# Attention kernel: the fresh values as four 32-row products, outputs in one bank per head, scores in three banks

## The chip, the cores and the metric

The kernel runs on one core of one Trainium2 chip. The metric is the device time of one execution in microseconds (us). The core has five engines that run their own instruction streams and meet only at semaphores: TensorE (PE; its weight loads are listed apart as PEld), VectorE (DVE), ScalarE (ACT), GpSimd (POOL) and SyncE (SP), which here only issues DMA transfers. Matrix products land in PSUM, which has 8 banks of 512 fp32 values for each of 128 partitions.

## The reference, cut to what matters

Inputs are 32 sequences of 32 tokens with 512 features (B, S, HID). One layer of attention over a paged cache, with its output projection, is added to the input, and then a small matrix for each sequence (chosen by `condition`) mixes the tokens.

```python
q = rope(rmsnorm(x @ Wq.T, q_norm_w), pos)     # 32 heads of 128
k = rope(rmsnorm(x @ Wk.T, k_norm_w), pos)     # 8 key heads of 128
v = x @ Wv.T                                   # 8 value heads of 128
k_all = concat([k_cache[block_table], k])      # 512 cached + 32 fresh keys
v_all = concat([v_cache[block_table], v])
scores = q k_all / sqrt(128), cached keys beyond cache_seqlens masked
o = softmax(scores) @ v_all
x = x + o @ Wo.T
x = x + einsum('bct,bcd->bdt', x, weights[condition])
```

Four query heads share one key head, so for one sequence and one key head there are 4 x 32 = 128 query rows. The part that the change touches is the share of the 32 fresh values in `probs @ v_all`.

## The kernel before, in words

Three parts follow each other. `project` (to about 330 us of the profile) computes q, k and v, `attend` (to about 953 us) does the attention, and `finish` does the projection with Wo and the mixing.

`attend` works through 256 units, one for each sequence and key head: 8 units are a batch (one sequence), and 4 units are a quad. Each engine runs a function `step(u)` over the units in order. The loop body holds 16 units, and an engine works on several units at different stages in one step. The order inside a step is the order in the code; nothing plans it at run time. An engine waits at a semaphore for a count, and everything behind that wait in its stream waits too.

One PE step u (L671 to L718) issues, in this order:

- the scores of unit u: two halves of 272 keys, each with three products (high and low parts of q and k), L684 to L686. Unit u writes two banks, `SP_[u % 2]`. It waits for `max_done`, that is for DVE to have read the scores of unit u-2 (L678);
- the transposes of the probabilities of unit u-3 (four of 128x128, L693). For the last unit of a quad there is a fifth one for the fresh probabilities of the quad: `prob_fresh` holds 32 fresh keys of each of 4 heads side by side, so that its transpose has head i in rows 32i to 32i+31 (L698);
- the cached values of unit u-4, four products of 128x128 in fp32 with the stationary `v_raw` (L710). Head 0 of a quad first waits for `o_evac` of the quad before the last (L706), since `outT` has two buffers (one bank each), one for a quad, four heads in a bank. At the first unit of a batch PE also waits for the gathered rows of `v_raw` (L704);
- after head 3 of a quad, the fresh values (L717): four products over all 128 rows. The stationary `v_fresh[:, par, k, i, :]` has the values of head i in rows 32i to 32i+31 and zeros elsewhere, and the moving operand is all of `pT_fresh`. The zeros are set once by a memset on POOL at the start (L448), for which SP waits ahead of its first load of fresh values (L344).

One ACT step (L724 to L761): copy of transposed probabilities of unit u-3 out of PSUM (L729), at a quad's end the copy of the fresh ones (L733), exponential of unit u (L739), scaling of the probabilities of unit u-1 (L746), and at a quad's end, last, the copy of the quad's outputs out of `outT` (L757 and L759 for the first quad of a batch, L761 for the second), which counts `o_evac`.

One DVE step: the low part of k of unit u (L850), for unit u-2 the masked scores with their maximum (L865, counts `max_done`), the reciprocal of unit u-3's sum (L874), the bias of unit u-2 (L878), and once a quad each the high and low part of q (L832, L837).

One POOL step: the high part of k (L773), gathers of the next batch's value rows (L165, an indirect DMA, four in a batch, the last one in step 4 of a batch), and in step 3 of each quad the scaled fresh probabilities (L790). SP loads key pages, fresh queries, keys and values (L176, L177, L184, L640) and stores outputs (L644).

Of the kernel before, what the change touches and what calls it, by code (L numbers as in the profile page):

```python
# [13 lines left out]
P = 128  # L14
# [104 lines left out]
class Shared(Scope):  # L119
# [3 lines left out]
    def __init__(self, nc):  # L123
        super().__init__(nc)
        sb, sem = self.sb, self.sem
        self.ident = sb("ident", [P, P])
        self.q_scale = sb("q_scale", [P, UNITS])
        self.q_nscale = sb("q_nscale", [P, UNITS])
        self.table = sb("table", [1, B * NPP], I32)
        self.page_i = sb("page_i", [P, B * VCH], I32)  # L130
        self.slot_of_p = sb("slot_of_p", [P, 1])
        self.v_row = sb("v_row", [P, B * VCH], I32)
        self.row_now = sb("row_now", [P, 2, VCH], I32)
        self.seq_i = sb("seq_i", [P, B], I32)
        self.key = sb("key", [P, CACHED])
        self.q_rs = sb("q_rs", [P, TILES, HQ])
        self.q_raw = sb("q_raw", [P, 2, HK * P])
        self.v_fresh = sb("v_fresh", [P, 2, HK // QUAD, QUAD, D])
        self.k_raw = sb("k_raw", [P, 2, PLACES, HK * PSIZE])
        self.v_raw = sb("v_raw", [P, 2, VCH, HK * D])  # L140
        self.o_raw = sb("o_raw", [P, 2, B, R * S])
        self.wo_raw = sb("wo_raw", [P, 2, R, HID])
        self.attn_in, self.rows_done, self.row_set = sem("attn_in"), sem("rows_done"), sem("row_set")
        self.vf_zero = sem("vf_zero")
        self.k_in = [sem("k_in0"), sem("k_in1")]
        self.v_in = [sem("v_in0"), sem("v_in1")]
        self.q_in = [sem("q_in0"), sem("q_in1")]
        self.vf_in = [sem("vf_in0"), sem("vf_in1")]
        self.kqv_sent = [sem(f"kqv_sent{i}") for i in range(4)]
        self.o_sent = [sem("o_sent0"), sem("o_sent1")]  # L150
        self.o_in = [sem("o_in0"), sem("o_in1")]
        self.wo_in = [sem("wo_in0"), sem("wo_in1")]
# [27 lines left out]
def load_fresh_v(nc, sh, v_f, par, b):  # L180

    src = v_f[bass.ds(b, 1)].rearrange("o s (k i d) -> s i (o k) d", i=QUAD, d=D)
    for i in range(QUAD):
        nc.sync.dma_start(sh.v_fresh[i * S:(i + 1) * S, par, :, i, :], src[:, i, :, :]).then_inc(sh.vf_in[par], 16)  # L184

# [5 lines left out]
def project(nc, sh, xT, w_all, seq_tile, seq, inv_freq, sidx, q_w, k_w, pages, page_of_chunk, kT, v_c, iota, ident_d, kq_f, v_f):  # L191
# [3 lines left out]
    with s.ctx:  # L195
# [84 lines left out]
        def _(sp):  # L280
# [34 lines left out]
            def step(u):  # L315
# [25 lines left out]
                if v.static() and v.n() == NU - TILES + 3:  # L341

                    sp.wait_ge(out_sent[0], 16 * ((NU - TILES) // 4 + 1))
                    sp.wait_ge(sh.vf_zero, 1)  # L344
                    for b in range(2):
# [100 lines left out]
        def _(pool):  # L446
            nc.gpsimd.memset(minus_half[:, :], -0.5).then_inc(const_set, 1)
            nc.gpsimd.memset(sh.v_fresh[:, :, :, :, :], 0.0).then_inc(sh.vf_zero, 1)  # L448
            pool.wait_ge(const_set, 1)
# [118 lines left out]
def attend(nc, sh, late, kT, v_c, kq_f, v_f, o_f, woT):  # L568
# [3 lines left out]
    with s.ctx:  # L572
# [20 lines left out]
        o_out = late.o_out  # L593
        SP_ = [s.ps(f"scores{i}", [P, 2, 512]) for i in range(2)]
        TPa = s.ps("probsT", [P, 512])
        TPf = s.ps("freshT", [P, 512])
        OP = s.ps("outT", [P, 2, QUAD * P])

# [71 lines left out]
        def _(pe):  # L670
            def step(u):  # L671
                if u.within(UNITS):
# [4 lines left out]
                    wait(pe, khi_done, u.n(1))  # L677
                    wait(pe, max_done, u.n(-1))  # L678
                    cols = slice(head(u) * P, (head(u) + 1) * P)
                    hi, lo = q_hi[:, quad2(u), cols], q_lo[:, quad2(u), cols]  # L680
                    for half in range(2):
                        ks = slice(half * HALF, (half + 1) * HALF)
                        out = SP_[p2][:, half, 0:HALF]
                        nc.tensor.matmul(out, hi, k_hi[:, p4, ks], start=True, stop=False)  # L684
# [4 lines left out]
                if v.within(UNITS):  # L689
# [5 lines left out]
                    if head(v) == QUAD - 1:  # L695
                        wait(pe, pf_done, v.quad(1))
                        wait(pe, fresh_evac, v.quad())
                        nc.tensor.transpose(TPf[:, 0:P], prob_fresh[:, :], ident[:, :]).then_inc(ptf_done, 1)  # L698
                w = u.back(4)
                if w.within(UNITS):  # L700
# [4 lines left out]
                    if head(w) == 0:  # L705
                        wait(pe, o_evac, w.quad(-1))  # L706
                    wait(pe, pt_evac, w.n(1))
                    out = OP[:, g2, head(w) * P:(head(w) + 1) * P]
                    for c in range(4):
                        mm = nc.tensor.matmul(out, v_raw[:, par, c, hd], pT[:, w.slot(2), c * P:(c + 1) * P], start=(head(w) == 0 and c == 0), stop=False, skip_group_check=True)  # L710
                    mm.then_inc(pv_done, 1)
                    if head(w) == QUAD - 1:
                        if h == QUAD - 1:
                            wait(pe, vf_in[par], trips(w) * FRESH_IN)
                        wait(pe, fresh_evac, w.quad(1))
                        for i in range(QUAD):
                            mm = nc.tensor.matmul(OP[:, g2, i * P:(i + 1) * P], v_fresh[:, par, h // QUAD, i, :], pT_fresh[:, g2, :], start=False, stop=True, skip_group_check=True)  # L717
                        mm.then_inc(quad_done, 1)  # L718
# [4 lines left out]
        def _(act):  # L723
            def step(u):  # L724
                v = u.back(3)
                if v.within(UNITS):
# [3 lines left out]
                    if head(v) == QUAD - 1:  # L730
                        wait(act, ptf_done, v.quad(1))
                        wait(act, quad_done, v.quad(-1))
                        nc.scalar.copy(pT_fresh[:, quad2(v), :], TPf[:, 0:P]).then_inc(fresh_evac, 1)  # L733
                if u.within(UNITS):
                    if head(u) == 0:
# [5 lines left out]
                                         accum_out=total[:, u.slot(NS):u.slot(NS) + 1]).then_inc(exp_done, 1)  # L741
                x = u.back(1)
                if x.within(UNITS):
                    part = prob[:, quad2(x), head(x), 0:CACHED]
                    wait(act, rec_done, x.n(1))
                    nc.scalar.activation(part, part, ACT.Copy, scale=rtotal[:, quad2(x), head(x):head(x) + 1]).then_inc(pn_done, 1)  # L746
                w = u.back(4)
                if w.within(UNITS) and head(w) == QUAD - 1:
# [6 lines left out]
                    if h == QUAD - 1:  # L755
                        dst = sh.o_raw[:, 0:KEPT, bass.ds(batch(w), 1), :].rearrange("p h o c -> p h (o c)")
                        nc.scalar.copy(dst, OP[:, g2, 0:KEPT * P].rearrange("p (h c) -> p h c", c=P))  # L757
                        wait(act, o_sent[1 - par], trips(w, par) * 16)
                        nc.scalar.copy(o_out[:, 0:(QUAD - KEPT) * P], OP[:, g2, KEPT * P:]).then_inc(o_evac, 1)  # L759
                    else:  # L760
                        nc.scalar.copy(o_out[:, (QUAD - KEPT) * P:], OP[:, g2, :]).then_inc(o_evac, 1)  # L761

# [33 lines left out]
        def _(dve):  # L796
# [42 lines left out]
            def step(u):  # L839
# [16 lines left out]
                if v.within(UNITS):  # L856
                    par, h, p4 = (v.j // HK) % 2, v.j % HK, v.slot(NS)
                    if h == 0:
# [5 lines left out]
                    waits(dve, dve_passed, masked + [(s_done, v.n(1)), (exp_done, v.n(-1))])  # L864
                    nc.vector.tensor_tensor_reduce(score[:, v.slot(2), :].rearrange("p (a c) -> p a c", a=2), SP_[v.slot(2)][:, :, 0:HALF],  # L865
                                                   mask[:, :].rearrange("p (a c) -> p a c", a=2), 1.0, -3e38, ALU.add, ALU.max,
# [190 lines left out]
```

## Time and profile before

| | |
|---|---|
| time, median of 3 runs | 1139.36 us (1137.86 to 1139.52) |
| the profiled execution | 1142.14 us, span 1140.2 us |
| PE busy | 1099.0 us (96%), 7440 instructions |
| PEld busy | 999.2 us (88%) |
| DVE busy | 889.4 us (78%) |
| ACT busy | 726.0 us (64%) |
| POOL busy | 632.7 us (55%) |
| DMA | 238.20 MB, mean 209 GB/s |

The profile is of one execution. Its span is from the first to the last instruction; what lies around the span is in the execution's own time. Busy time of PE counts overlapping matmuls once, and the end of a matmul is modelled, so that the start of one to the start of the next says more than a duration. An fp32 product of 128x128 shows as two matmuls with a weight load each, a transpose as one. "Idle before" is the time that the engine had nothing running ahead of a row, with what released it.

### The profile page before, as it was taken

How to read it: one execution, taken by the hardware profiler on the slowest of the kernel's cores; microseconds unless marked ns; L12 is line 12 of the kernel's file. 1: busy time of each engine (PE TensorE's matmuls, PEld its weight loads, DVE VectorE, ACT ScalarE, POOL GpSimd, SP SyncE). 2: the span in 40 equal slices, each digit the busy share in tenths (PEclk: the TensorE clock that was granted, in tenths of full speed). 3: DMA queues.
4: the chain of work that ended last, by engine and by line, in shares of the span. 5: the costliest groups of instructions: out<-in, count | busy, mean ns of one | idle time of the engine just before them, and what ended most of it. 6: DMA issues, size and time to landing. Idle time of an engine off the chain costs nothing. (4 is left out here: it accounts for less than half of the span.)

```text
span 1140.2 us, 27530 instructions
## 1 busy us (share of the span) xinstructions
PE 1099.0 (96%) x7440; PEld 999.2 (88%) x7440; DVE 889.4 (78%) x2018; ACT 726.0 (64%) x1497; POOL 632.7 (55%) x727
## 2 busy tenths in 40 slices
PE   7989999999959999999999999999999999999998
PEld 5867788888849999999999999999999998888885
DVE  6289998888878888888888888888888885455545
ACT  4344555555538999999999999999999893000000
POOL 0177999888966666666666666666666560000000
PEclk9999999999978999999999999999999999999999
DMA  6555333333265878787878787888788852653521
GB/s 235 210 175 166 121 121 120 118 116 120 81 193 193 301 262 305 262 306 268 297 264 296 257 299 264 293 276 305 261 301 270 285 184 90 175 161 110 158 63 74
DMA packets 197562, 238.20 MB, mean 209 GB/s; under 512 B 18323, under 2 KB 162195, under 8 KB 196116
## 3 DMA queue, kind: packets, MB, share of 16 engines
q1 hardware_dynamic: 177554, 170.51, 45.8%
q0 software_dynamic: 18432, 67.12, 17.0%
q10 hardware_dynamic: 1538, 0.13, 0.1%
q8 instruction: 16, 0.26, 0.1%
q14 instruction: 22, 0.18, 0.0%
HBM read 197.84 MB, written 39.85 MB: 208 GB/s over the span
## 5 line engine op out<-in xcount | busy, mean ns | idle before, releaser
L710 PE MATMUL outT<-pT,v_raw 128*128 128x128 f32 x2048 | 272.3, 276 | 5.6 <-DMA v_raw<-in_v_c,row_now 5.5
L710 PEld LDWEIGHTS outT<-pT,v_raw 128*128 128x128 f32 x2048 | 248.7, 192 | 9.8 <-DMA v_raw<-in_v_c,row_now 9.6
L739 ACT ACTIVATE prob<-score,nbias,q_scale 128x544 f32<-128x544 f32 x256 | 215.8, 843 | 57.2 <-DVE nbias L878 55.0
L865 DVE CUSTOM_DVE_ANT_0 score<-scores,mask 128x544 f32<-128x544 f32 x256 | 184.6, 721 | 69.4 <-PE scores L686 54.4
L773 POOL TENSOR_SCALAR k_hi<-k_raw 128x544 fp32r<-128x544 f32 x256 | 197.7, 781 | 40.5 <-PE scores L686 27.4
L850 DVE TENSOR_TENSOR k_lo<-k_raw,k_hi 128x544 fp32r<-128x544 f32 x256 | 198.6, 776 | 5.3 <-POOL k_hi L773 3.0
L746 ACT ACTIVATE prob<-prob,rtotal 128x512 f32<-128x512 f32 x256 | 181.6, 709 | 0.0
L684 PE MATMUL scores<-k_hi,q_hi 128*128 128x272 f32 x512 | 170.3, 333 | 9.6 <-DVE q_lo L837 4.7
L165 POOL DMA_INDIRECT v_raw<-in_v_c,row_now x128 | 148.7, 1161 | 41.8 <-issue 28.7
L461 POOL TENSOR_TENSOR o_raw<-o_raw,v_raw 128x256 f32<-128x256 f32 x160 | 142.5, 911 | 27.4 <-ACT o_raw L419 26.8
L693 PE MATMUL probsT<-ident,prob 128*128 128x128 f32 x1024 | 154.1, 273 | 0.7 <-ACT pT L729 0.4
L377 PE MATMUL QP<-w_hi,x_hi 128*128 128x512 f32 x368 | 151.6, 412 | 1.0 <-DVE w_lo L538 1.0
L729 ACT COPY pT<-probsT 128x512 f32<-128x512 f32 x256 | 146.4, 572 | 6.1 <-PE probsT L693 4.9
L686 PE MATMUL scores<-k_hi,q_lo 128*128 128x272 f32 x512 | 149.2, 291 | 0.0
L685 PE MATMUL scores<-k_lo,q_hi 128*128 128x272 f32 x512 | 148.9, 291 | 0.0
L379 PE MATMUL QP<-w_hi,x_lo 128*128 128x512 f32 x368 | 145.0, 394 | 0.0
L378 PE MATMUL QP<-w_lo,x_hi 128*128 128x512 f32 x368 | 144.2, 392 | 0.0
L416 ACT ACTIVATE o_raw<-QP 128x512 f32<-128x512 f32 x80 | 47.9, 599 | 121.5 <-PE QP L379 121.5
L693 PEld LDWEIGHTS probsT<-ident,prob 128*128 128x128 f32 x1024 | 122.0, 141 | 1.4 <-ACT prob L746 0.6
L684 PEld LDWEIGHTS scores<-k_hi,q_hi 128*128 128x128 f32 x512 | 98.6, 192 | 10.9 <-DVE q_lo L837 5.1
L685 PEld LDWEIGHTS scores<-k_lo,q_hi 128*128 128x128 f32 x512 | 98.8, 193 | 0.0
L686 PEld LDWEIGHTS scores<-k_hi,q_lo 128*128 128x128 f32 x512 | 97.7, 191 | 0.0
(106 smaller groups left out, 1933.9 us busy)
## 6 DMA issues: line engine op xcount, KB each, us to landing
k_raw<-in_kT SPq DMA_DIRECT2D x512, 128.0 KB
kq_fresh<-o_raw SPq DMA_DIRECT2D x80, 256.0 KB, 2.3
q_raw<-kq_fresh SPq DMA_DIRECT2D x32, 512.0 KB, 4.5
heads_out<-o_out SPq DMA_DIRECT2D x32, 384.0 KB, 3.8
o_raw<-heads_out SPq DMA_DIRECT2D x6, 2048.0 KB, 9.5
wo_raw<-in_w_all SPq DMA_DIRECT2D x11, 1024.0 KB, 5.5
wo_raw<-in_woT SPq DMA_DIRECT2D x8, 1024.0 KB, 11.5
v_fresh_all<-o_raw SPq DMA_DIRECT2D x16, 256.0 KB, 2.3
```

The source lines that it names most:

```text
L165: nc.gpsimd.indirect_dma_start(sh.v_raw[:, par, c, :], None, v_c, bass.IndirectOffsetOnAxis(sh.row_now[:, par, c:c + 1], 0), bounds_check= ...
L377: nc.tensor.matmul(bank[:, :], x_hi[:, k, cols], w_hi[:, slot, k, :], start=(k == 0), stop=False)
L684: nc.tensor.matmul(out, hi, k_hi[:, p4, ks], start=True, stop=False)
L685: nc.tensor.matmul(out, hi, k_lo[:, p4, ks], start=False, stop=False)
L686: mm = nc.tensor.matmul(out, lo, k_hi[:, p4, ks], start=False, stop=True)
L693: tr = nc.tensor.transpose(TPa[:, c * P:(c + 1) * P], prob[:, quad2(v), head(v), c * P:(c + 1) * P], ident[:, :])
L710: mm = nc.tensor.matmul(out, v_raw[:, par, c, hd], pT[:, w.slot(2), c * P:(c + 1) * P], start=(head(w) == 0 and c == 0), stop=False, skip_ ...
L739: nc.scalar.activation(prob[:, quad2(u), head(u), :], score[:, u.slot(2), :], ACT.Exp, bias=nbias[:, u.slot(NS):u.slot(NS) + 1], scale=q_s ...
L746: nc.scalar.activation(part, part, ACT.Copy, scale=rtotal[:, quad2(x), head(x):head(x) + 1]).then_inc(pn_done, 1)
L773: nc.gpsimd.tensor_scalar(k_hi[:, p4, :].rearrange("p (n c) -> p n c", c=PSIZE), k_raw[:, par, :, h * PSIZE:(h + 1) * PSIZE], 1.0, 1.0, AL ...
L850: nc.vector.tensor_tensor(k_lo[:, p4, :].rearrange("p (n c) -> p n c", c=PSIZE), k_raw[:, par, :, h * PSIZE:(h + 1) * PSIZE], k_hi[:, p4, ...
L865: nc.vector.tensor_tensor_reduce(score[:, v.slot(2), :].rearrange("p (a c) -> p a c", a=2), SP_[v.slot(2)][:, :, 0:HALF], mask[:, :].rearr ...
```

## The change

The stationary operand of a fresh product becomes the 32 rows that are not zero, and the moving operand the same 32 rows of `pT_fresh`; the four products use the four row quarters of the array. Each head of a quad gets an output bank of its own, four banks in all, and `outT` has one buffer instead of two. `freshT` moves into unused columns of the fourth of these banks. The scores have three banks: even units use banks 0 and 1, odd units banks 1 and 2. Each unit does the half in its own bank first, and then waits until DVE has read the scores of unit u-1 before it does the half in the shared bank 1. Waits follow the banks: head 0 of a quad waits for `o_evac` of the quad just before, and `fresh_evac` is awaited ahead of head 3's cached values rather than ahead of the fresh products. ACT does the copy out of `outT` ahead of the scaling of unit u-1 instead of behind it. The memset and its semaphore go.

```diff
-        self.v_fresh = sb("v_fresh", [P, 2, HK // QUAD, QUAD, D])
+        self.v_fresh = sb("v_fresh", [P, 2, HK // QUAD, D])
...
-        nc.sync.dma_start(sh.v_fresh[i * S:(i + 1) * S, par, :, i, :], src[:, i, :, :]).then_inc(sh.vf_in[par], 16)
+        nc.sync.dma_start(sh.v_fresh[i * S:(i + 1) * S, par, :, :], src[:, i, :, :]).then_inc(sh.vf_in[par], 16)
...
-                    sp.wait_ge(sh.vf_zero, 1)
...
-            nc.gpsimd.memset(sh.v_fresh[:, :, :, :, :], 0.0).then_inc(sh.vf_zero, 1)
...
-        SP_ = [s.ps(f"scores{i}", [P, 2, 512]) for i in range(2)]
+        SP_ = s.ps("scores", [P, 3, 512])
         TPa = s.ps("probsT", [P, 512])
-        TPf = s.ps("freshT", [P, 512])
-        OP = s.ps("outT", [P, 2, QUAD * P])
+        OP = s.ps("outT", [P, QUAD, 512])
+        TPf = OP[:, QUAD - 1, P:2 * P]
...
-                    wait(pe, max_done, u.n(-1))
...
-                    for half in range(2):
+                    for shared in (False, True):
+                        wait(pe, max_done, u.n(0 if shared else -1))
+                        half = 1 - p2 if shared else p2
                         ks = slice(half * HALF, (half + 1) * HALF)
-                        out = SP_[p2][:, half, 0:HALF]
+                        out = SP_[:, p2 + half, 0:HALF]
...
                     if head(w) == 0:
-                        wait(pe, o_evac, w.quad(-1))
+                        wait(pe, o_evac, w.quad())
+                    if head(w) == QUAD - 1:
+                        wait(pe, fresh_evac, w.quad(1))
                     wait(pe, pt_evac, w.n(1))
-                    out = OP[:, g2, head(w) * P:(head(w) + 1) * P]
+                    out = OP[:, head(w), 0:P]
...
-                        wait(pe, fresh_evac, w.quad(1))
                         for i in range(QUAD):
-                            mm = nc.tensor.matmul(OP[:, g2, i * P:(i + 1) * P], v_fresh[:, par, h // QUAD, i, :], pT_fresh[:, g2, :], start=False, stop=True, skip_group_check=True)
+                            rows = slice(i * S, (i + 1) * S)
+                            mm = nc.tensor.matmul(OP[:, i, 0:P], v_fresh[rows, par, h // QUAD, :], pT_fresh[rows, g2, :], start=False, stop=True)
                         mm.then_inc(quad_done, 1)
...
+                w = u.back(4)
+                if w.within(UNITS) and head(w) == QUAD - 1:
+                    par, h, g2 = (w.j // HK) % 2, w.j % HK, quad2(w)
+                    wait(act, quad_done, w.quad(1))
...
+                    if h == QUAD - 1:
+                        dst = sh.o_raw[:, 0:KEPT, bass.ds(batch(w), 1), :].rearrange("p h o c -> p h (o c)")
+                        nc.scalar.copy(dst, OP[:, 0:KEPT, 0:P])
+                        wait(act, o_sent[1 - par], trips(w, par) * 16)
+                        nc.scalar.copy(o_out[:, 0:(QUAD - KEPT) * P].rearrange("p (h c) -> p h c", c=P), OP[:, KEPT:, 0:P]).then_inc(o_evac, 1)
+                    else:
+                        nc.scalar.copy(o_out[:, (QUAD - KEPT) * P:].rearrange("p (h c) -> p h c", c=P), OP[:, :, 0:P]).then_inc(o_evac, 1)
                 x = u.back(1)
                 if x.within(UNITS):
                     part = prob[:, quad2(x), head(x), 0:CACHED]
                     wait(act, rec_done, x.n(1))
                     nc.scalar.activation(part, part, ACT.Copy, scale=rtotal[:, quad2(x), head(x):head(x) + 1]).then_inc(pn_done, 1)
-                w = u.back(4)
...
```

## Rows read from the trace of the kernel before

**Rows 1.** Stages: window, length, busy us per engine (instructions), PE clock, DMA share, GB/s.
```profile
0.00:285.00 285.00, 267.41 (x1268) 216.73 (x1269) 228.98 (x359) 144.83 (x268) 204.77 (x212) 0.99 0.47 150
...
600.00:700.00 100.00, 98.47 (x845) 97.33 (x844) 84.85 (x234) 91.08 (x194) 62.93 (x78) 1.00 0.83 280
...
980.00:1141.00 161.00, 156.75 (x673) 125.63 (x671) 81.85 (x120) 0.00 (x0) 0.00 (x0) 1.00 0.38 112
```

**Rows 2.** Groups by line, 500 to 900 us: count, busy us, mean ns, idle before.
```profile
L710 PE MATMUL outT<-pT,v_raw 128*128 128x128 f32 x1341 | 178.7, 276 | 3.7 <-DMA v_raw<-in_v_c,row_now 3.7
...
L717 PE MATMUL outT<-pT_fresh,v_fresh 128*128 128x128 f32 x336 | 44.4, 275 | 0.0
L717 PEld LDWEIGHTS outT<-pT_fresh,v_fresh 128*128 128x128 f32 x336 | 40.9, 192 | 0.0
```

**Rows 3.** PE in order of time: start us, length us, line, tiles, count merged.
```profile
600.13 0.37 PE L684 MATMUL scores<-k_hi,q_hi 128*128 128x272 f32 x1
...
600.96 0.60 PE L693 MATMUL probsT<-ident,prob 128*128 128x128 f32 x4
601.40 1.06 PE L710 MATMUL outT<-pT,v_raw 128*128 128x128 f32 x8
602.29 1.06 PE L717 MATMUL outT<-pT_fresh,v_fresh 128*128 128x128 f32 x8
603.11 0.37 PE L684 MATMUL scores<-k_hi,q_hi 128*128 128x272 f32 x1
...
604.38 1.06 PE L710 MATMUL outT<-pT,v_raw 128*128 128x128 f32 x8
605.20 0.37 PE L684 MATMUL scores<-k_hi,q_hi 128*128 128x272 f32 x1
...
607.28 0.38 PE L684 MATMUL scores<-k_hi,q_hi 128*128 128x272 f32 x1
...
607.74 0.29 PE L684 MATMUL scores<-k_hi,q_hi 128*128 128x272 f32 x1
```

**Rows 4.** Waits of the whole run: in total us, times, longest us.
```profile
PEld outT L710 <- DMA v_raw<-in_v_c,row_now: 9.6, 17, 1.3
```

**Rows 5.** PE in order of time at the start of the next batch.
```profile
613.29 0.60 PE L693 MATMUL probsT<-ident,prob 128*128 128x128 f32 x4
614.24 1.16 PE L710 MATMUL outT<-pT,v_raw 128*128 128x128 f32 x8 [0.35 <-DMA v_raw<-in_v_c,row_now]
615.16 0.37 PE L684 MATMUL scores<-k_hi,q_hi 128*128 128x272 f32 x1
```

**Rows 6.** POOL in order of time, to the last gather for that batch.
```profile
605.36 0.86 POOL L790 TENSOR_TENSOR prob_fresh<-prob,rtotal 128x128 f32<-128x128 f32 x1 [2.06 <-DVE rtotal L874]
606.20 1.11 POOL L773 TENSOR_SCALAR k_hi<-k_raw 128x544 fp32r<-128x544 f32 x1
607.48 1.12 POOL L165 DMA_INDIRECT v_raw<-in_v_c,row_now  x1 [0.17 <-issue]
```

**Rows 7.** ACT in order of time around the copy of a quad's outputs.
```profile
603.27 0.19 ACT L739 ACTIVATION_READ_ACCUMULATOR prob<-score,nbias,q_scale 128x1 f32 x1
603.36 0.71 ACT L746 ACTIVATE prob<-prob,rtotal 128x512 f32<-128x512 f32 x1
603.97 0.35 ACT L757 COPY o_raw<-outT 128x256 f32 x1
604.23 0.37 ACT L759 COPY o_out<-outT 128x256 f32<-128x256 f32 x1
```

**Rows 8.** DVE in order of time: the reading of scores and the reciprocal.
```profile
604.29 0.73 DVE L865 CUSTOM_DVE_ANT_0 score<-scores,mask 128x544 f32<-128x544 f32 x1 [0.53 <-PE scores L686]
...
604.94 0.16 DVE L874 RECIPROCAL rtotal<-total 128x1 f32<-128x1 f32 x1
...
606.73 0.71 DVE L865 CUSTOM_DVE_ANT_0 score<-scores,mask 128x544 f32<-128x544 f32 x1
607.37 0.08 DVE L865 DVE_READ_ACCUMULATOR2_ANT top_s<- 128x1 f32 x1
```

More of the change, by code:

```diff
@@ L143, in __init__ @@
         self.attn_in, self.rows_done, self.row_set = sem("attn_in"), sem("rows_done"), sem("row_set")
-        self.vf_zero = sem("vf_zero")
         self.k_in = [sem("k_in0"), sem("k_in1")]
@@ L697, in step @@
                         wait(pe, fresh_evac, v.quad())
-                        nc.tensor.transpose(TPf[:, 0:P], prob_fresh[:, :], ident[:, :]).then_inc(ptf_done, 1)
+                        nc.tensor.transpose(TPf, prob_fresh[:, :], ident[:, :]).then_inc(ptf_done, 1)
                 w = u.back(4)
@@ L705, in step @@
                     if head(w) == 0:
-                        wait(pe, o_evac, w.quad(-1))
+                        wait(pe, o_evac, w.quad())
+                    if head(w) == QUAD - 1:
+                        wait(pe, fresh_evac, w.quad(1))
                     wait(pe, pt_evac, w.n(1))
-                    out = OP[:, g2, head(w) * P:(head(w) + 1) * P]
+                    out = OP[:, head(w), 0:P]
                     for c in range(4):
-                        mm = nc.tensor.matmul(out, v_raw[:, par, c, hd], pT[:, w.slot(2), c * P:(c + 1) * P], start=(head(w) == 0 and c == 0), stop=False, skip_group_check=True)
+                        mm = nc.tensor.matmul(out, v_raw[:, par, c, hd], pT[:, w.slot(2), c * P:(c + 1) * P], start=(c == 0), stop=False)
                     mm.then_inc(pv_done, 1)
@@ L732, in step @@
                         wait(act, quad_done, v.quad(-1))
-                        nc.scalar.copy(pT_fresh[:, quad2(v), :], TPf[:, 0:P]).then_inc(fresh_evac, 1)
+                        nc.scalar.copy(pT_fresh[:, quad2(v), :], TPf).then_inc(fresh_evac, 1)
                 if u.within(UNITS):
@@ L741, in step @@
                                          accum_out=total[:, u.slot(NS):u.slot(NS) + 1]).then_inc(exp_done, 1)
[L742 to L746, printed above, removed]
                 w = u.back(4)
@@ L756, in step @@
                         dst = sh.o_raw[:, 0:KEPT, bass.ds(batch(w), 1), :].rearrange("p h o c -> p h (o c)")
-                        nc.scalar.copy(dst, OP[:, g2, 0:KEPT * P].rearrange("p (h c) -> p h c", c=P))
+                        nc.scalar.copy(dst, OP[:, 0:KEPT, 0:P])
                         wait(act, o_sent[1 - par], trips(w, par) * 16)
-                        nc.scalar.copy(o_out[:, 0:(QUAD - KEPT) * P], OP[:, g2, KEPT * P:]).then_inc(o_evac, 1)
+                        nc.scalar.copy(o_out[:, 0:(QUAD - KEPT) * P].rearrange("p (h c) -> p h c", c=P), OP[:, KEPT:, 0:P]).then_inc(o_evac, 1)
                     else:
-                        nc.scalar.copy(o_out[:, (QUAD - KEPT) * P:], OP[:, g2, :]).then_inc(o_evac, 1)
+                        nc.scalar.copy(o_out[:, (QUAD - KEPT) * P:].rearrange("p (h c) -> p h c", c=P), OP[:, :, 0:P]).then_inc(o_evac, 1)
+                x = u.back(1)
+                if x.within(UNITS):
+                    part = prob[:, quad2(x), head(x), 0:CACHED]
+                    wait(act, rec_done, x.n(1))
+                    nc.scalar.activation(part, part, ACT.Copy, scale=rtotal[:, quad2(x), head(x):head(x) + 1]).then_inc(pn_done, 1)
             run(act, step, 4)
@@ L864, in step @@
                     waits(dve, dve_passed, masked + [(s_done, v.n(1)), (exp_done, v.n(-1))])
-                    nc.vector.tensor_tensor_reduce(score[:, v.slot(2), :].rearrange("p (a c) -> p a c", a=2), SP_[v.slot(2)][:, :, 0:HALF],
+                    nc.vector.tensor_tensor_reduce(score[:, v.slot(2), :].rearrange("p (a c) -> p a c", a=2), SP_[:, v.slot(2):v.slot(2) + 2, 0:HALF],
                                                    mask[:, :].rearrange("p (a c) -> p a c", a=2), 1.0, -3e38, ALU.add, ALU.max,
```

## The prediction

> **What bounds the kernel now.** I read the stages first. From 285 to 330 us the first part runs out, and until about 953 us the attention works with TensorE 98 to 99% busy at the full granted clock, ScalarE 91%, VectorE 85%, GpSimd 63% and DMA at 0.83 of its time [rows 1]. The reader is to see there that PE is the fullest engine, that its weight loads are just as full (97%), and that ScalarE has only 9% to give. The stages before and after are not touched: `project` loses one memset on an engine that is idle at that point, `finish` loses nothing.
>
> Then the groups of 500 to 900 us: PE idles only ahead of the cached values of a batch's first unit, for the gathered rows [rows 2]. So time taken from PE in this stage is time gained, as long as nothing else comes last, and time added to PE is time lost. The fresh products are 336 matmuls with 336 loads in 42 quads: 8 matmuls and 8 loads a quad.
>
> Then the order of time on PE. A step with the fresh products lasts from 600.13 to 603.11, 2.98 us; the next one without them to 605.20, 2.09 us [rows 3]. So the fresh products cost 0.89 us a quad, which is 8 x 0.111 us. The cached values, eight such matmuls, take the same 0.89 us (601.40 to 602.29). A matmul itself is listed with 0.275 us and a load with 0.192 us [rows 2]: they overlap with their neighbours, and 0.111 us is the pace.
>
> Last the waits. In the whole run the loads of L710 stood 9.6 us in 17 of the 32 batches for the gather [rows 4]. In one of them the transposes start at 613.29. The usual step from there to the cached values is 0.44 us (600.96 to 601.40) [rows 3], so PE was ready at 613.73 and started at 614.24 [rows 5]. The last gather for that batch was issued at 607.48, 6.25 us before PE was ready and 6.76 us before it started [rows 6]. Back from the gather: the high part of k, `prob_fresh`, the reciprocal on DVE at 604.94, behind a reading of scores at 604.29 that waited for PE [rows 6, 8]. Those are the scores of the step that starts at 603.11, right behind a fresh group [rows 3]. So from 603.11 to 614.24 two paths run side by side, PE's own (with the other fresh group of the batch in it) and that of the last gather, and they are equal to half a microsecond.
>
> **The change part by part.**
>
> *Fresh products, the stream.* Before: 0.89 us a quad. After, there are still 8 matmuls and 8 loads, each of 128 columns, over 32 rows. Upper bound: nothing overlaps and the pace stays at 0.111 us, 0.89 us. Lower bound: all four products side by side, the two matmuls of one product in turn, 2 x 0.111 = 0.22 us. Between lies what the order of issue suggests: the two matmuls of a product use the same rows and follow each other, and the first of the next product may start with the second of this one, which leaves 5 paces, 0.56 us. The rows can't separate the ends: with loads as full as matmuls [rows 1], the pace can be that of the loads (then 0.89) or of the matmuls (then 0.56). I take the middle of these two, 0.72 us.
>
> The Trainium skill ("TensorE: Matmul & The Clock Gate", section "LDWEIGHTS (loading the stationary operand)") says that the load of 32 rows takes as long as that of 128, since the columns count. By it alone the stream would stay at the 0.89 us above; the trace of before, with whole-array loads only, can't test it.
>
> *Fresh products, the two switches.* No instruction of the kernel before works on a part of the rows, so no row has the price of going from 128 rows to 32 and back. Lower bound: nothing. The nearest seen change of operand kind, from the fp32 values to the scores, costs nothing (eight matmuls and then the scores in 0.82 us, 604.38 to 605.20) [rows 3]. Upper bound: PE starts from empty. Then the matmul before must end, which is 0.275 - 0.111 = 0.165 us after its pace, and the first one behind is slower: a start after a wait has 1.16 us for eight instead of 1.06, and the scores follow after 0.92 instead of 0.82 us [rows 3, 5]: 0.10 us. Together 0.27 us a switch. With the weight load exposed too (0.192 us) it is 0.46. I take the end of the running matmul alone, 0.165 us a switch, 0.33 us a quad, because a product in a row quarter and one over all rows use the same cells in different ways and the loads can go ahead.
>
> The Trainium skill ("TensorEngine Tiling (Array Packing)", section "Tiling Modes") says that changing the tiling mode drains TensorE. By that rule the two switches a quad are the 0.33 us above or more; without it a quad would be 0.33 us shorter. The trace shows no change of mode.
>
> So a quad's fresh products take 0.72 + 0.33 = 1.05 us instead of 0.89: +0.16 us, over 64 quads +10.2 us on PE.
>
> *What the gather gives back.* Of the two fresh groups of a batch one lies beside the gather's path. Where PE waits for the gather today, the longer group only fills the wait: 17 x 0.16 = -2.7 us [rows 4].
>
> *One output buffer.* Head 0 of the next quad must wait until ACT has read all four banks. ACT's copy now stands behind the exponential: at 603.36, when that ends, instead of 603.97. It lasts from 603.97 to 604.60, 0.63 us, so it would end at 603.99; the last fresh matmul ends at 602.29 + 1.06 = 603.35, so the copy hardly waits [rows 3, 7]. PE wants the banks at 604.38 [rows 3]: 0.39 us to spare. With a fresh group 0.16 us longer both sides move together. Cost 0. If the cover goes (a fresh group shorter by over 0.39 us), the wait is the excess. What the copy is moved past is the scaling of unit u-1, later by 0.6 us, to about 604.6; the transposes that need it come two PE steps on, after 607.28 - 1.3 = 606.0 [rows 3]. The copy of `pT` behind it keeps its place, since ACT has the same work. SP's store of the outputs only starts earlier.
>
> *Three score banks.* The second half of unit u waits until DVE has read unit u-1. The tightest step: DVE reads until 607.37 + 0.08 = 607.45, PE starts that half at 607.74, 0.29 us to spare; in the step before, DVE is through at 605.02 and PE starts at 605.20 + 0.46 = 605.66 [rows 3, 8]. A load starts some 0.2 us before its matmul, so the tight step can lose a little. It comes about once a quad (the step in which DVE also splits q): at the 0.10 us of a restart at most 64 x 0.10 = 6.4 us, at least 0. I take 1.5 us, nearer to 0 because 0.29 is more than a load.
>
> *No cost.* `fresh_evac` is awaited one group of cached values earlier, but ACT makes that copy a whole step ahead. `freshT` in another bank, no `vf_zero`, and the same four DMA issues of fresh values with the same bytes: 0, hidden behind PE in every case.
>
> Sum: 10.2 - 2.7 + 1.5 = +9.0 us. The profiled execution had 1142.1 us (span 1140.2), which becomes 1151.1 us. The median of the runs is 2.8 us below that execution: **1148.4 us**.
>
> **The rivals.**
>
> *Overlap without a price at the switches (faster).* The loads go ahead, no draining: 0.56 us instead of 0.89, -0.33 us a quad. For it: the change of operand kind that the trace has is free [rows 3]. Against: a whole-row and a quarter-row product can't be in the same cells. It would not gain 64 times: the path of the gather keeps its length, so that in the batches that wait today one group in two gives nothing. 32 x 0.33 = 10.6, plus up to 15 x 0.33 = 5 in the batches that don't wait, less 1.5: about -10 us, 1129 us. With all four side by side (0.22 us) 32 x 0.67 = 21.4: 1120 us; there the banks come 0.28 us late after each quad and the gather takes the same time away. It decides from a switch price under 0.165 us with matmuls that overlap.
>
> The Trainium skill's page on TensorE (section "Part 3: Packing small matmuls — row/col tiling") has matmuls in different row groups start about 4 ns apart and gives 3.07 times for four of 32 rows by 512. With that the stream would be an estimate of 0.89 / 3.07 = 0.29 us. It would bring this rival near its far end.
>
> *No difference.* Either the overlap pays the switches just so (0.56 + 0.33 = 0.89 us), or the products run one behind the other without any switch price, so that the change does nothing on PE. Then +1.5 us and the small change of the waits: 1140 us.
>
> *No overlap and dear switches.* 0.89 + 2 x 0.27 = 1.42 us, +0.53 us a quad, 34 us; all of the 9.6 us of waits for the gather is filled; +1.5: +26 us, 1165 us. For it: loads at 97%. Against: it needs the worse end of both unknowns.
>
> **How the numbers follow.** My forecast (PE slower by 0.05 to 0.35 us a quad, 1142 to 1158 us) gets 0.40, the faster rival 0.33, no difference 0.14, dear switches 0.13. This kernel's runs can tell 0.2% (2.3 us) from no change. Faster: 0.33. Same: 0.14 and a sliver of the forecast's lower edge, 0.15. Slower: 0.52. The range for 8 in 10 goes from 1126 us, which takes most of the faster rival without its far end, to 1166 us.
>
> **What would show it.** The step that holds the fresh products, in PE's order of time: 3.14 us if I am right, 2.65 or less by the faster rival, 3.5 by the dear switches; a gap or a longer first matmul at L717 and at the scores behind it would show the two switches. The waits for the gather: fewer than 17 if PE got slower, 25 or more if it got faster. A new wait of PE at L710 for ACT, or at L684 for DVE, of more than a few us in total would show the smaller banks as the cause. My prediction is wrong if the fresh group is shorter than 0.85 us from the first of its matmuls to the scores, whatever the waits do.

## The result, and the profile after

| | |
|---|---|
| changed kernel, median of 5 runs | 1131.99 us (1131.03 to 1134.51) |
| the one before, beside it | 1139.36 us |
| ratio | 0.9941, 95% interval 0.9924 to 0.9958 |
| profiled execution | span 1132.4 us (before 1140.2) |

The change makes the kernel 7.4 us faster; I forecast 9 us slower. The time lies in the range (1126 to 1166), close to the rival "overlap without a price at the switches" (1129), but not for that rival's reasons: its fresh group had more time in the products and none in the switches.

The order of time on PE, the changed kernel, to be held against [rows 3] (L712 are the cached values, L719 the fresh ones):

```profile
600.63 0.37 PE L684 MATMUL scores<-k_hi,q_hi 128*128 128x272 f32 x1
...
601.90 1.06 PE L712 MATMUL outT<-pT,v_raw 128*128 128x128 f32 x8
602.89 0.50 PE L719 MATMUL outT<-pT_fresh,v_fresh 32*128 32x128 f32 x8
603.32 0.39 PE L684 MATMUL scores<-k_hi,q_hi 128*128 128x272 f32 x1
603.55 0.29 PE L685 MATMUL scores<-k_lo,q_hi 128*128 128x272 f32 x1
...
604.18 0.60 PE L693 MATMUL probsT<-ident,prob 128*128 128x128 f32 x4
604.76 1.16 PE L712 MATMUL outT<-pT,v_raw 128*128 128x128 f32 x8
605.68 0.37 PE L684 MATMUL scores<-k_hi,q_hi 128*128 128x272 f32 x1
```

The eight matmuls of the fresh group take 0.43 us up to the scores instead of 0.82. The eight of the cached values ahead of them take 0.99 us instead of 0.89; this goes with the row quarters, since it is 0.99 us in e2 and e3 too and 0.89 us in e1, which has whole rows in the new banks. The step lasts 2.69 us instead of 2.98: 0.29 us less a quad, so a fresh group costs 0.60 us, not 0.89. But the next step has grown from 2.09 to 2.36 us: the cached values start 0.58 us after the transposes instead of 0.44, and, behind this wait, the scores follow after 0.92 us instead of 0.81.

The weight loads show the two switches as well. First the kernel before, then the changed one, around the same groups:

```profile
602.18 0.97 PEld L717 LDWEIGHTS outT<-pT_fresh,v_fresh 128*128 128x128 f32 x8
603.08 0.19 PEld L684 LDWEIGHTS scores<-k_hi,q_hi 128*128 128x128 f32 x1
```

```profile
602.89 0.31 PEld L719 LDWEIGHTS outT<-pT_fresh,v_fresh 32*128 32x128 f32 x8
603.32 0.19 PEld L684 LDWEIGHTS scores<-k_hi,q_hi 128*128 128x128 f32 x1
```

Before, the first load of the group starts 0.11 us ahead of its matmul (602.29) and that of the scores 0.03 us ahead (603.11). After, both start with their matmul (602.89 and 603.32). No load goes ahead over a switch.

Who PE waited for between 500 and 890 us (total us, times, longest):

```profile
PEld outT L712 <- DMA v_raw<-in_v_c,row_now: 5.8, 9, 1.1
...
PEld outT L712 <- ACT o_out L756: 3.0, 13, 0.3
...
PEld scores L684 <- DVE top_s L867: 0.2, 1, 0.2
```

and over the whole run, against [rows 4]:

```profile
PEld outT L712 <- DMA v_raw<-in_v_c,row_now: 13.2, 16, 2.2
```

The wait for ScalarE's copy of the outputs (L756) is new. That for DVE's reading of the scores hardly exists in this stretch. Over the whole run the waits for the gather are as many as before (16 against 17), and longer.

A batch is best measured on POOL, which sets the row numbers once a batch, when PE has finished a fresh group. First the kernel before, then the changed one, each in batches without a wait for the gather:

```profile
747.23 0.19 POOL L171 COPY row_now<-v_row 128x4 int32 x1 [2.97 <-PE outT L717]
765.92 0.19 POOL L171 COPY row_now<-v_row 128x4 int32 x1 [2.96 <-PE outT L717]
784.61 0.18 POOL L171 COPY row_now<-v_row 128x4 int32 x1 [2.97 <-PE outT L717]
```

```profile
594.52 0.43 POOL L170 COPY row_now<-v_row 128x4 int32 x1 [2.62 <-PE outT L719]
...
612.92 0.48 POOL L170 COPY row_now<-v_row 128x4 int32 x1 [2.78 <-PE outT L719]
...
631.37 0.42 POOL L170 COPY row_now<-v_row 128x4 int32 x1 [2.74 <-PE outT L719]
```

That is 18.69 us before and 18.43 after. Two fresh groups give 0.58 us; the long step after one of them, 2.36 against 2.09 us, takes 0.27 back, and 0.02 us more goes to the slower first score matmul after the other (0.23 us to the next instead of 0.21). What is left is 0.29 us, and 0.26 us was measured. Times 32 batches that is 8.5 us, of which the longer waits for the gather take a little. The mean over all 30 intervals on POOL goes from 19.16 to 18.88 us.

So of 64 x 0.29 = 18.6 us that PE gained, 7.4 arrived. The experiments ask what the gain is made of, and what took the other 11 us.

### The profile page after: what moved, and what is told of

It reads as the page before. It is cut to its first block and busy times, and to the rows that moved or that the text cites. A ratio compares the mean times of both kernels' runs of the same rounds, so it can differ in the third digit from the quotient of the medians.

```text
span 1132.4 us, 27561 instructions
## 1 busy us (share of the span) xinstructions
PE 1085.9 (96%) x7440; PEld 967.4 (85%) x7440; DVE 884.7 (78%) x2018; ACT 724.1 (64%) x1497; POOL 635.2 (56%) x726
## 5 line engine op out<-in xcount | busy, mean ns | idle before, releaser
L712 PE MATMUL outT<-pT,v_raw 128*128 128x128 f32 x2048 | 274.9, 277 | 9.9 <-DMA v_raw<-in_v_c,row_now 9.4
L712 PEld LDWEIGHTS outT<-pT,v_raw 128*128 128x128 f32 x2048 | 249.2, 192 | 17.4 <-DMA v_raw<-in_v_c,row_now 13.2
L763 ACT ACTIVATE prob<-prob,rtotal 128x512 f32<-128x512 f32 x256 | 182.7, 714 | 0.0
L164 POOL DMA_INDIRECT v_raw<-in_v_c,row_now x128 | 147.9, 1155 | 41.6 <-issue 30.5
```

Of the source, the lines that this page charges most:

```text
L164: nc.gpsimd.indirect_dma_start(sh.v_raw[:, par, c, :], None, v_c, bass.IndirectOffsetOnAxis(sh.row_now[:, par, c:c + 1], 0), bounds_check= ...
```

## The experiments

Twelve kernels ran. Each ratio is to the kernel before on the same chip.

**e1: whole rows in the new banks.**

```diff
-                            rows = slice(i * S, (i + 1) * S)
-                            mm = nc.tensor.matmul(OP[:, i, 0:P], v_fresh[rows, par, h // QUAD, :], pT_fresh[rows, g2, :], start=False, stop=True)
+                            mm = nc.tensor.matmul(OP[:, i, 0:P], v_fresh[:, par, h // QUAD, i, :], pT_fresh[:, g2, :], start=False, stop=True)
```

> The changed kernel with one thing undone: the fresh products run over all 128 rows again (zero-padded values, set by the memset), while the four output banks, the three score banks and the earlier copy on ScalarE stay. Theory A (the gain is the overlap of the row quarters; the smaller banks cost something): the group goes back from 0.43 to 0.82 us or more up to the next scores, the step from 2.69 to about 2.98 us, ScalarE is in time for the next quad, and the kernel is at or above the one before: 1139 to 1144 us. Rival B (the gain comes from the rearranged banks and the earlier copy, not from the quarters): it stays near the changed kernel, 1130 to 1134 us.

Measured: 1139.29 us, ratio 1.0001 (0.9987 to 1.0015). Rival B is out: without the quarters nothing is gained. And the banks, the waits and the new order on ScalarE together cost nothing as long as PE is at its old pace.

**e2: all four products in one quarter.**

```diff
-                            rows = slice(i * S, (i + 1) * S)
+                            rows = slice(0, S)
```

> The changed kernel with all four 32-row products on rows 0 to 31, so that three of the four heads get the first head's fresh values and probabilities; instruction count, sizes and banks stay. Theory A (products overlap because they stand in different quarters): eight matmuls one behind the other, 8 x 0.111 = 0.89 us from first to the scores, plus the 0.10 us at the entry: steps of 3.1 us, 1148 to 1158 us. Rival C (a product over 32 rows is shorter by itself, wherever it stands): the group keeps its 0.43 us and the time its 1132 us.

Measured: 1159.26 us, ratio 1.0169 (1.0139 to 1.0199). In PE's order of time:

```profile
600.04 1.15 PE L719 MATMUL outT<-pT_fresh,v_fresh 32*128 32x128 f32 x8
601.12 0.39 PE L684 MATMUL scores<-k_hi,q_hi 128*128 128x272 f32 x1
```

The same eight matmuls take 1.08 us up to the scores in one quarter and 0.43 us in four. Rival C is out: 32 rows are not faster by themselves. They are not slower either. The cached values ahead take 0.99 us here too and would take 0.81 us with the scores right behind, so the group costs 0.99 + 1.08 - 0.81 = 1.26 us. That is the 0.89 us of eight matmuls at the pace of whole rows, and 0.37 us besides. The whole gain is that different quarters run side by side. Theory A held in kind; the 1159 us lie just above its range (1148 to 1158), since it had priced only the entry into the quarter.

**e3: the group twice.**

```diff
-                        for i in range(QUAD):
+                        for i, last in [(n % QUAD, n >= QUAD) for n in range(2 * QUAD)]:
```

> The changed kernel with the group of four 32-row products issued twice in each quad, so that the fresh share is added twice. It separates the stream from the two switches. Theory A: of the 0.53 us between the cached values' end and the scores, 0.10 is the price of entry and 0.43 the stream, so the second group adds 0.40 to 0.45 us a quad: the step goes from 2.69 to 3.1 us, up to +27 us less what the waits give back, 1146 to 1158 us. Rival D (the stream itself is nearly free, 0.22 us, and the rest is the draining at both ends): +0.2 us a quad, 1136 to 1143 us.

Measured: 1139.0 us, ratio 0.9989 (0.9973 to 1.0006), some 6 us above the changed kernel.

```profile
610.62 0.73 PE L719 MATMUL outT<-pT_fresh,v_fresh 32*128 32x128 f32 x16
611.28 0.39 PE L684 MATMUL scores<-k_hi,q_hi 128*128 128x272 f32 x1
```

Sixteen matmuls take 0.66 us, so the second group adds 0.23 us, two paces of 0.111: all four products run side by side, and rival D is right about the stream. (Ten of the 41 groups between 500 and 890 us took 0.79 to 0.85 us instead, one in each pass of the loop of 16 units; the loads for the scores came some 0.25 us late there, and the profile names nothing that they waited for.) What is left of a group's 0.60 us, 0.37 us, is the price of the two switches, the same as in e2. My expectation (theory A) had taken the 0.43 us for the stream; it was wrong in that. The 6 us are less than 64 x 0.23 = 14.7 us, because the longer group fills waits: between 500 and 890 us none for ScalarE's copy is left, and those for the gather are 2.3 us instead of 5.8.

**e4 and e5: earlier gathers, in the changed kernel and in the one before.**

```diff
-GATHER_AT = (1, 3, 5, 6)
+GATHER_AT = (1, 3, 4, 5)
```

> The changed kernel with the last two of the four gathers of a batch issued one unit earlier (steps 1, 3, 4, 5 instead of 1, 3, 5, 6). Theory A: PE stood 13.2 us (loads) for the gather, in 16 batches; that goes, and 8 to 14 us of the lost gain come back: 1118 to 1125 us. Rival E (the gather's DMA is bound by the queues, so that an earlier issue lands no earlier, or POOL's high part of k comes late instead): 1130 to 1134 us or slower.

> The kernel before with the last two of the four gathers of a batch issued one unit earlier, as in e4 for the changed kernel. It asks whether the waits for the gather cost the kernel before what they show. Theory F (an undisturbed batch lasts 18.70 us there and the waits of 9.6 us come on top): its batches all go to 18.7 us, 1130 to 1134 us, as fast as the changed kernel. Rival G (the earlier gathers disturb VectorE and ScalarE by as much, as the 18.72 us of every batch of e4 against 18.43 us of an undisturbed one of the changed kernel suggest): 1136 to 1141 us.

Measured: e4 1132.83 us, ratio 0.9939 (0.9918 to 0.9959); e5 1139.68 us, ratio 1.0001 (0.9993 to 1.001). No wait for the gather is left in either, and neither is faster: theories A and F are out, and the times are those of rivals E and G. What comes instead is regular. POOL's batch mark in e4:

```profile
590.79 0.35 POOL L170 COPY row_now<-v_row 128x4 int32 x1 [3.31 <-PE outT L719]
609.54 0.45 POOL L170 COPY row_now<-v_row 128x4 int32 x1 [3.31 <-PE outT L719]
628.26 0.35 POOL L170 COPY row_now<-v_row 128x4 int32 x1 [3.31 <-PE outT L719]
```

Between 500 and 890 us every batch lasts 18.69 to 18.75 us. In e5 it is 18.97 to 19.07 us, but for one of 18.72, and PE's wait moved to the transposes:

```profile
PEld probsT L693 <- issue: 6.3, 19, 0.4
...
PE probsT L693 <- ACT pT L729: 1.8, 10, 0.2
```

This wait comes once a batch. VectorE's rows of e5 tell two kinds of batches apart, which alternate:

```profile
601.51 0.66 POOL L773 TENSOR_SCALAR k_hi<-k_raw 128x544 fp32r<-128x544 f32 x1
601.54 0.91 DVE L832 CAST q_hi<-q_raw 128x512 fp32r<-128x512 f32 x1
...
620.83 0.41 DVE L832 CAST q_hi<-q_raw 128x512 fp32r<-128x512 f32 x1
621.03 0.71 POOL L773 TENSOR_SCALAR k_hi<-k_raw 128x544 fp32r<-128x544 f32 x1
621.17 1.15 DVE L850 TENSOR_TENSOR k_lo<-k_raw,k_hi 128x544 fp32r<-128x544 f32 x1
```

In the one kind VectorE's split of q takes 0.91 us instead of 0.41 to 0.43, in the other the split of k behind it 1.15 us instead of 0.73, each time beside GpSimd's high part of k. VectorE's next split of k then begins 12.04 us after POOL's mark in the batches of 18.97 us and 12.12 us in those of 19.05, but 11.79 us in the one of 18.72: a batch is longer by as much as VectorE is late. So moving a gather moved POOL's other work as well, and made VectorE's slower. This fits every batch of e5 between 400 and 880 us, but it was not tested by itself.

**e6: only the three score banks, in the kernel before.**

```diff
-                    wait(pe, max_done, u.n(-1))
...
-                    for half in range(2):
+                    for shared in (False, True):
+                        wait(pe, max_done, u.n(0 if shared else -1))
+                        half = 1 - p2 if shared else p2
```

> The kernel before with three score banks instead of four, and the wait for VectorE's reading of the unit just before ahead of the shared half; outputs, fresh products and the order on ScalarE stay. Theory A (VectorE is 0.29 us or more ahead of that wait in every step): within 1.5 us of the kernel before, 1138 to 1141 us. Rival H (the loads of the shared half can't be fetched ahead past the wait, so that each unit pays up to 0.1 us): 1145 us or more.

Measured: 1138.96 us, ratio 0.9994 (0.9982 to 1.0005). Rival H is out; the fourth score bank was not needed.

**e7: ScalarE's copy behind the scaling again.** The block with L754 to L758 of the changed kernel moves behind the scaling (L763), nothing else.

> The changed kernel with ScalarE's copy of the outputs behind the scaling of the probabilities again, as before; everything else stays. Theory A (with one output buffer PE waits for this copy): the copy starts 0.6 us later, PE's head 0 waits 0.7 to 0.8 us instead of 0.15 in every quad whose start is not covered by the gather, 18.9 to 19.3 us a batch: 1140 to 1155 us, so that the rearranged copy is what makes the change a gain. Rival J (the chains over ScalarE and VectorE shift with it and absorb most): 1133 to 1138 us.

Measured: 1156.91 us, ratio 1.0147 (1.0125 to 1.0168). Between 500 and 890 us:

```profile
PEld outT L712 <- ACT o_out L761: 12.3, 20, 0.6
...
PE outT L712 <- issue: 7.9, 17, 0.5
```

A batch lasts 19.46 to 19.53 us. With one output buffer the copy stands on PE's path, and its place on ScalarE is worth some 24 us. Rival J is out; theory A had the cause, with a range (1140 to 1155) that was too low.

**e8: the copy counted in halves.** Head 0 waits for the first two banks, head 2 for the others.

```diff
-                        wait(pe, o_evac, w.quad())
+                        wait(pe, o_half, w.quad())
+                    if head(w) == 2:
+                        wait(pe, o_evac, w.quad())
```

> The changed kernel with the copy of a quad's outputs counted in two halves: head 0 of the next quad waits only for banks 0 and 1, head 2 for banks 2 and 3; in the second quad of a batch the copy is made in two pieces of 256 for that. Theory A (the one output buffer costs 0.15 us and a restart of 0.10 us in one quad of two, and hides the gather's path): an undisturbed batch goes from 18.43 to about 18.2 us, but waits for the gather grow, together 1126 to 1131 us. Rival I (ScalarE, 92 to 94% busy, is what binds, and the extra piece of 0.1 us makes it later): 1132 us or slower.

Measured: 1131.38 us, ratio 0.9926 (0.9904 to 0.9948), no difference from the changed kernel that these runs can tell. But underneath two things moved against each other, as theory A had it (its 1126 to 1131 us end just short of the time). The shortest batches went from 18.40 to 18.14 us: the wait for ScalarE and the slower start behind it are gone, 0.26 us. And the waits for the gather between 500 and 890 us nearly doubled:

```profile
PEld outT L714 <- DMA v_raw<-in_v_c,row_now: 11.0, 16, 1.1
```

**e9: e8 with early gathers.**

> e8 with the early gathers of e4: no wait for the gather, and half a copy to wait for. Theory A (the two waits cover each other, so that taking one away brings only the other): both gone, 18.1 to 18.4 us a batch, 1117 to 1125 us. Rival G (the early gathers lengthen the chain over VectorE and ScalarE, which then sets 18.7 us a batch): 1130 to 1134 us.

Measured: 1131.91 us, ratio 0.9933 (0.9921 to 0.9945), batches of 18.7 to 18.8 us as in e4. Theory A is out and rival G is right: the early gathers set a third path at 18.7 us, whatever ScalarE's copy does. Between 500 and 890 us it shows as a wait for VectorE's reading of the scores, ahead of the half in the shared bank, about once a batch:

```profile
PEld scores L684 <- DVE top_s L871: 5.1, 21, 0.3
```

So the three score banks cost nothing only as long as VectorE is in time.

**e10, e11, e12: the last gather awaited late.** The last gather of a batch counts on a semaphore of its own, and PE waits for it only ahead of the one product that reads it. POOL's order stays.

```diff
+                        if h == 0 and c == VCH - 1:
+                            wait(pe, sh.v_last[par], trips(w) * 16)
```

> The changed kernel with a semaphore of its own for the last of the four gathers: PE waits for three of them ahead of a batch's first unit and for the fourth only ahead of the first product that reads it, six matmuls or 0.66 us later. GpSimd's order is not touched, unlike in e4. Theory K (three paths of nearly equal length, of which the gather's is the longest in part of the batches): the waits of 0.4 to 0.6 us go without moving anything else; nearly all batches at 18.4 us, mean of the trips from 18.88 to 18.5: 1119 to 1126 us. Rival G (the chain over VectorE and ScalarE takes over as in e4, 18.7 us a batch): 1130 to 1133 us.

> e8 (the copy counted in halves) with the late wait for the last gather of e10. In e8 undisturbed batches lasted 18.2 us, but waits for the gather grew to 11.0 us between 500 and 890 us. Theory K: both go, 18.2 to 18.35 us a batch, 1113 to 1121 us, and this is the full gain of 0.29 us a quad less the restarts. Rival G: 18.6 us or more, 1128 us or slower.

> The kernel before with the late wait for the last gather. Theory K: its batches all go to 18.70 us (mean of the trips 19.16 before), 1127 to 1131 us; against that the row quarters with the smaller banks (e10) are worth 5 to 9 us, the same as without the late wait. Rival G (as in e5, where early gathers gave nothing): 1136 to 1140 us.

| kernel | median us | ratio | usual batch, us |
|---|---|---|---|
| before, late wait (e12) | 1131.72 | 0.9928 (0.9912 to 0.9944) | 18.70 |
| changed, late wait (e10) | 1124.75 | 0.9866 (0.9845 to 0.9887) | 18.43 |
| changed, halves and late wait (e11) | 1119.44 | 0.9819 (0.9800 to 0.9839) | 18.17 |

POOL's batch mark in e11:

```profile
602.18 0.49 POOL L171 COPY row_now<-v_row 128x4 int32 x1 [2.54 <-PE outT L724]
620.36 0.42 POOL L171 COPY row_now<-v_row 128x4 int32 x1 [2.48 <-PE outT L724]
638.51 0.48 POOL L171 COPY row_now<-v_row 128x4 int32 x1 [2.54 <-PE outT L724]
```

and its group of cached values over the whole run, with all of the idle time ahead of it:

```profile
L717 PEld LDWEIGHTS outT<-pT,v_raw 128*128 128x128 f32 x2048 | 249.6, 192 | 2.0 <-DMA v_raw<-in_v_c,row_now 1.2 <-ACT o_raw L759 0.4
```

Theory K is nearest in all three, though e12 lies 0.7 us above its range (1127 to 1131). The waits for the gather nearly go (0.2 to 1.2 us in each run), with no other path taking over; in e10 the wait for ScalarE's copy stays and grows (6.5 us in 25 waits over the whole run, against 3.9 us in 15 in the changed kernel). A usual batch of e11 is 0.53 us shorter than one of e12, which is nearly all of the 2 x 0.29 us. The times differ by 12.3 us where 32 such batches would make 17; where the rest stays was not found. e11 beats both kernels: 21 us below the one before, some 13 below the changed one.

## Why the prediction was wrong

**The stream of the fresh group: wrong, and this turned the sign.** I took 0.72 us, halfway between 0.89 and 0.56, because loads and matmuls were equally full and the order of issue would let only neighbours overlap. e3 measured 0.23 us, my lower bound. That is 0.49 us a quad, or 31 us in the sum. Both arguments fell. The loads of different quarters don't queue: eight loads, listed with 0.181 us or more each, are through in 0.31 us. And the second matmul of a product does not hold up the next product, or four products could not take two paces. The halfway value was no reading of a row. The trace had nothing on this, and the honest forecast between 0.22 and 0.89 would have had to carry more weight on the faster side. The Trainium skill's "TensorE: Matmul & The Clock Gate" (section "Part 3: Packing small matmuls — row/col tiling"), which has matmuls in different row groups start almost together, agrees with e2 and e3. The Trainium skill's section "LDWEIGHTS (loading the stationary operand)" of the same page says that 32 rows load as long as 128. The trace agrees for one load alone (0.182 us against 0.192), but the stream did not stay at the 0.89 us that I had worked out from it alone.

**The two switches: right in kind and nearly in size, but not by the reason given.** 0.33 us a quad forecast, 0.37 measured (0.60 less 0.23 by e3, 1.26 less 0.89 by e2), of which 0.10 us shows ahead of the group (0.99 instead of 0.89 us) and the rest between the group and the scores. How the rest divides between filling and leaving the quarters wasn't separated. I had taken 0.165 us for each, because the loads could go ahead. They don't: the first load behind either switch starts with its matmul. That the sum came out near is in part luck. By the rule of the Trainium skill's "TensorEngine Tiling (Array Packing)" (section "Tiling Modes"), that changing the mode drains TensorE, there had to be a price, and the trace agrees. The rival that had none was wrong there, and right about the sign. Its 1129 us came close because its 0.56 us a group (five paces and no switches) is nearly the 0.60 us that are 0.23 and 0.37: that was luck. And the time fell into my range only because the range was drawn to take in this rival.

Together: a group of 0.60 us, not 1.05; PE 0.29 us shorter a quad, not 0.16 longer.

**The gather beside one fresh group of two: the path was right, the term was not.** That a gain would not come 64 times stood in the rival, with 15 batches still giving a part. The waits for the gather indeed stayed, 13.2 us, and e10 shows what they hide: 1132.0 to 1124.75 us, 7 us. My own term of -2.7 us, a longer group filling waits, turned round with the sign of the group. In the usual batch PE's path did not even get shorter than the gather's, since the new wait for ScalarE lies in it. e8 shows that: with this wait gone, those for the gather nearly doubled.

**One output buffer at no cost: wrong.** I let 0.39 us be to spare and put the threshold there. The group became 0.29 us shorter and the wait came, 0.14 us and 0.11 for the slower start behind it, in one quad of two. The 0.39 us was read in a quad soon after a wait for the gather, in which ScalarE had caught up [rows 7]. In a batch without that wait the kernel before shows less:

```profile
775.23 0.19 ACT L739 ACTIVATION_READ_ACCUMULATOR prob<-score,nbias,q_scale 128x1 f32 x1
775.33 0.71 ACT L746 ACTIVATE prob<-prob,rtotal 128x512 f32<-128x512 f32 x1
...
776.13 1.06 PE L710 MATMUL outT<-pT,v_raw 128*128 128x128 f32 x8
```

The exponential is through at 775.33 for cached values at 776.13; with 0.63 us for the copies only 0.17 us is to spare. The changed kernel bears it out:

```profile
604.08 0.36 ACT L754 COPY o_raw<-outT 128x256 f32 x1
604.34 0.38 ACT L756 COPY o_out<-outT 128x256 f32<-128x256 f32 x1
```

The copies end at 604.72, and PE starts its cached values at 604.76. And that the copy's place matters so much (e7) I had not worked out: I moved it at cost 0 and did not price what it would be without the move.

**Three score banks at 1.5 us: small as forecast, and less.** e6 found between 2.0 us faster and 0.6 us slower. e1 found no cost for all the bank changes together. I had read a load as starting some 0.2 us before its matmul, which is its length; the rows above have 0.11 and 0.03 us. It did no harm, since VectorE was in time.

**What would show it.** I had named 2.65 us or less for the step by the faster rival and 3.14 for mine; it is 2.69. I had said that a fresh group under 0.85 us up to the scores would show me wrong; it is 0.43. I had expected 25 or more waits for the gather where PE got faster; they stayed at 16, since the wait for ScalarE took up what PE had gained on that path (without it, in e8, they are 24).

## What to carry to other kernels

Small products that fill only a quarter of the rows each are worth placing in different quarters, even for one short group: here 8 fp32 matmuls went from 0.89 to 0.60 us, of which 0.37 is the price of going there and back, so that longer groups should gain more (a second group added 0.23 us). In one quarter they lose: 1.26 us. Each product had an output bank of its own; no run tried the quarters with a shared bank. When several paths are equally long (here PE's own, the last gather's, ScalarE's copy, and the one over VectorE), a shorter PE shows in full only after each of them is moved out of its way, and moving one alone can show nothing: e8 alone gave nothing, with the late wait it gave 5.3 us. Waiting for a transfer right ahead of the one product that reads it is nearly free and was worth 7 to 9 us in both kernels, while issuing it earlier gave nothing; and the slack of a wait is to be read in a stretch where no other wait has just let the engines catch up.

## What the runs showed of the hardware

- Four fp32 products over 32 rows in four quarters, with an output bank each: a second such group adds 0.23 us (e3), the time of one product over all rows (two matmuls of 0.111 us) [rows 3].
- The same four in one quarter keep the pace of whole rows: the group costs 1.26 us with both switches (e2), 0.37 us more than over all 128 rows (0.89 us).
- Going from whole rows to quarters and back costs 0.37 us in all at the full granted clock of this stage (1.00, which is 2.4 GHz), and the first weight load behind each switch starts with its matmul instead of 0.11 or 0.03 us ahead of it.
- In e5, beside GpSimd's high part of k, VectorE's split of q took 0.91 us instead of 0.41 to 0.43, or its split of k 1.15 us instead of 0.73.
